# Latent attention: probabilities normalised on GpSimd, scores in two passes from stacked key halves, queries doubled by DMA

### What is the reference?

```python
def latent_attention(x, latents):              # x: context (8, 64, 256); latents: (8, 512, 256)
    xn, zn = layer_norm(x), layer_norm(latents)
    q = (zn @ Wq).reshape(b, Nz, 8, 64).transpose(0, 2, 1, 3)
    kv_in = concatenate([xn, zn], axis=1)      # 512 + 64 = 576 keys
    k, v = heads_of(kv_in @ Wk), heads_of(kv_in @ Wv)
    alphas = softmax(einsum('bhqd,bhfd->bhqf', q * 64 ** -0.5, k))
    return einsum('bhqf,bhfd->bhqd', alphas, v) -> rows @ Wout
```

### Which lines change?

The queries' high and low parts lie in one tile per head that fills all 128 rows with the same 64 rows twice; VectorE and ScalarE write one half, eight DMAs per batch copy it to the other. The keys' high part lies in one row half and the low part in the other. A product of the low queries with these keys and one of the high queries with them, accumulated, give the scores in two passes (with them the low x low product, which was left out before). The projections go queries, keys, values instead of values, queries, keys. GpSimd multiplies the tile by the reciprocal; VectorE only makes the reciprocal, always behind the next tile's maximum except for the last tile. The rows to which the attention is added are loaded into the output tile, in place of a tile of their own. The core of the diff:

```diff
@@ -1016,22 +1016,17 @@
         affine = sb("c_affine", [P, 4, C])
         wscale = sb("c_wscale", [P, 3])
         ones = sb("c_ones", [P, P])
-        ctx_k_hi = sb("c_ctx_k_hi", [P, CH, B * S], F32R)
-        ctx_k_lo = sb("c_ctx_k_lo", [P, CH, B * S], F32R)
+        ctx_k = sb("c_ctx_k", [P, H, B * S], F32R)
         ctx_v = sb("c_ctx_v", [S, B, INNER])
         xz = sb("c_xz", [P, T, D])
-        xr = sb("c_xr", [P, T, D])
         z0 = sb("c_z0", [P, T, D])
         z1 = xz
         zt = sb("c_zt", [P, C, N])
         z_hi = sb("c_z_hi", [P, C, N], F32R)
         z_lo = sb("c_z_lo", [P, C, N], F32R)
-        q_hi = [sb(f"c_q_hi{e}", [P, CH, N], F32R) for e in range(2)]
-        q_lo = [sb(f"c_q_lo{e}", [P, CH, N], F32R) for e in range(2)]
-
-        k_hi = sb("c_k_hi", [P, CH, F], F32R)
-        k_lo = sb("c_k_lo", [P, CH, F], F32R)
+        q_parts = sb("c_q_parts", [P, 2, H, N], F32R)
+        k_parts = sb("c_k_parts", [P, H, F], F32R)
         v_rows = sb("c_v_rows", [P, T, INNER])
         v_ctx = sb("c_v_ctx", [S, INNER])
         probs = [sb(f"c_probs{e}", [P, T, F]) for e in range(2)]
@@ -1057,23 +1052,27 @@
         var_x, rs_x, r3_done = sig("c_var_x", 1), sig("c_rs_x", 1), sig("c_r3", 1)
         zhi_done, zlo_done = sig("c_zhi", 1), sig("c_zlo", 1)
         proj_done, proj_act, proj_dve = sig("c_proj", 14), sig("c_proj_act", 14), sig("c_proj_dve", 8)
-        vctx_done, kctx_done = sig("c_vctx", 1), sig("c_kctx", 2)
+        vctx_done, kctx_done = sig("c_vctx", 1), sig("c_kctx", 1)
         score_done, max_done, exp_done = sig("c_score", 32), sig("c_max", 32), sig("c_exp", 32, 2)
         inv_done, norm_done = sig("c_inv", 32), sig("c_norm", 32)
+        twice_in = [sig(f"c_twice_in{c}", 32) for c in range(CH)]
         turned, ev_act, ev_dve = sig("c_turned", 40, 10), sig("c_ev_act", 24, 2), sig("c_ev_dve", 16, 2)
         av_done, heads_done = sig("c_av", 4, 4), sig("c_heads", 4, 1)
         wout_done, x3_done = sig("c_wout", 2), sig("c_x3", 2, 2)
         ft_done, f_hi, f_lo = sig("c_ft", 2), sig("c_fhi", 2), sig("c_flo", 2, 2)
         ff_done, y_done, kept = sig("c_ff", 2), sig("c_y", 2, 4), sig("c_kept", 16, 16)
         SETUP_DVE, SETUP_ACT = 12 + CH, 7 + CH + B
+
+        halves = ((0, slice(0, 64), slice(64, 128)), (1, slice(64, 128), slice(0, 64)))
+        HI, LO = 0, 1
         dve_own, pool_own = sig("c_dve_own"), sig("c_pool_own")
         block = own.enter_context(nc.Block())
         w_raw = {"wq": probs[0][:, :, :].rearrange("p a b -> p (a b)")[:, 0:C * INNER].rearrange("p (c n) -> p c n", c=C),
                  "wk": probs[1][:, :, :].rearrange("p a b -> p (a b)")[:, 0:C * INNER].rearrange("p (c n) -> p c n", c=C),
                  "wv": probs_t[0][:, 0:2, :]}
-        ctx_rows, lin_rows = xr[:, :, :], x3[:, 0:2, :]
-        tern_rows, above, ctx_norm = [heads[:, a:b, :].rearrange("p a b -> p (a b)").rearrange("p (t d) -> p t d", d=D)
+        lin_rows = x3[:, 0:2, :]
+        tern_rows, above, ctx_rows = [heads[:, a:b, :].rearrange("p a b -> p (a b)").rearrange("p (t d) -> p t d", d=D)
                                       for a, b in ((0, 1), (1, 2), (2, 4))]
         ctx_zt = probs_t[1][:, 0:C, :]
         MEDIA_W, MEDIA_B, LAT_W, LAT_B = range(4)
@@ -1116,8 +1115,15 @@
             def rows_through(j):
-                sp.wait_ge(x3_done.sem, x3_done.at(j, 0))
-                sp.dma_start(xr[:, :, :], x2_dram[bass.ds(j * N, N), :].rearrange("(t p) d -> p t d", p=P)).then_inc(xr_in.sem, 16)
+                sp.wait_ge(kept.sem, kept.at(j, 0))
+                sp.dma_start(x3[:, :, :], x2_dram[bass.ds(j * N, N), :].rearrange("(t p) d -> p t d", p=P)).then_inc(xr_in.sem, 16)
+
+            def queries_twice(j):
+
+                for c in range(CH):
+                    sp.wait_ge(proj_dve.sem, proj_dve.at(j, c + 1))
+                    for e, on, other in halves:
+                        sp.dma_start(q_parts[other, :, 2 * c + e, :].bitcast(F32), q_parts[on, :, 2 * c + e, :].bitcast(F32)).then_inc(twice_in[c].sem, 16)
             def store(j):
                 sp.wait_ge(y_done.sem, y_done.at(j, 2))
@@ -1125,9 +1131,11 @@
             sp.wait_ge(s_dve.sem, SETUP_DVE)
+            queries_twice(0)
             with sp.Fori(0, B - 1) as i:
                 rows_through(i)
                 load_z(i + 1)
+                queries_twice(i + 1)
                 store(i)
             rows_through(B - 1)
             store(B - 1)
@@ -1154,24 +1162,20 @@
             first = Chain(pool, pool_own.sem)
             rsqrt(first, var_z, rs_z, 0, 1, 0)
             rsqrt(first, var_z, rs_z, 0, 2, 1)
-            pool.wait_ge(rs_z.sem, rs_z.at(0, 2))
-            for e in range(2):
-                for q in (q_hi[e], q_lo[e]):
-                    chain.wait()
-
-                    chain.link(pool.memset(q[64 * (1 - e):64 * (1 - e) + 64, :, :].bitcast(U32), 0))
             def values_of_context(j):
                 wait_apart(pool, av_done.sem, av_done.at(j, 0), passed.sem)
-                for dst, src in ((k_hi, ctx_k_hi), (k_lo, ctx_k_lo)):
-                    pool.tensor_copy(dst[:, :, N:F], src[:, :, bass.ds(j * S, S)]).then_inc(kctx_done.sem, 1)
+                pool.tensor_copy(k_parts[:, :, N:F], ctx_k[:, :, bass.ds(j * S, S)]).then_inc(kctx_done.sem, 1)
                 pool.tensor_copy(v_ctx[:, :], ctx_v[:, bass.ds(j, 1), :].rearrange("p a n -> p (a n)")).then_inc(vctx_done.sem, 1)
             def turn(j, more, chain):
-                if more:
-                    rsqrt(chain, var_z, rs_z, j + 1, 1, 0)
-                    rsqrt(chain, var_z, rs_z, j + 1, 2, 1)
+                for k in range(H * T):
+                    wait_apart(pool, inv_done.sem, inv_done.at(j, k + 1), passed.sem)
+                    p = probs[k // T % 2][:, k % T, :]
+                    pool.tensor_scalar(p, p, inv[:, k:k + 1], None, ALU.mult).then_inc(norm_done.sem, 1)
+                    if more and k + 1 in (4 * T, 6 * T):
+                        rsqrt(chain, var_z, rs_z, j + 1, k // T // 2, k // T // 2 - 1)
                 if more:
                     values_of_context(j + 1)
                 rsqrt(chain, var_x, rs_x, j, 1, 2)
@@ -1225,19 +1229,17 @@
                     pe.wait_ge(zlo_done.sem, zlo_done.at(j, 1))
                 for u in range(first, last_one + 1):
-                    if 6 <= u < 10:
-                        pe.wait_ge(proj_act.sem, proj_act.at(j, u - 4 + 1))
-                    elif u >= 10:
-                        pe.wait_ge(proj_dve.sem, proj_dve.at(j, u - 10 + 1))
+                    if u >= 6:
+                        pe.wait_ge(proj_dve.sem, proj_dve.at(j, u - 4 - 2 + 1))
                     o = pool4[u % 4]
                     for d in range(C):
-                        if u >= 6:
-                            name, c = ("wq", u - 6) if u < 10 else ("wk", u - 10)
+                        if u < 10:
+                            name, c = ("wq", u - 2) if u < 6 else ("wk", u - 6)
                             cols = slice(c * P, (c + 1) * P)
                             last = three_pass(pe, o, w_hi[name][:, d, cols], w_lo[name][:, d, cols],
                                               z_hi[:, d, :], z_lo[:, d, :], d == 0, d == C - 1)
                         else:
-                            cols = slice((u - 2) * P, (u - 1) * P)
+                            cols = slice((u - 10) * P, (u - 9) * P)
                             last = three_pass(pe, o, z_hi[:, d, cols], z_lo[:, d, cols],
                                               w_hi["wv"][:, d, :], w_lo["wv"][:, d, :], d == 0, d == C - 1)
                     last.then_inc(proj_done.sem, 1)
@@ -1246,12 +1248,13 @@
                 k = T * hh + t
                 if k >= 2:
                     pe.wait_ge(exp_done.sem, exp_done.at(j, k + 1 - 2))
-                c, e = hh // 2, hh % 2
                 cols = slice(t * P, (t + 1) * P)
+                if t == 0 and hh % 2 == 0:
+                    pe.wait_ge(twice_in[hh // 2].sem, twice_in[hh // 2].at(j, 32))
                 for half in range(2):
-                    keys = slice(half * F // 2, (half + 1) * F // 2)
-                    last = three_pass(pe, score_v[k % 2][:, half, :], q_hi[e][:, c, cols], q_lo[e][:, c, cols],
-                                      k_hi[:, c, keys], k_lo[:, c, keys], True, True)
+                    o, keys = score_v[k % 2][:, half, :], k_parts[:, hh, half * F // 2:(half + 1) * F // 2]
+                    pe.matmul(o, q_parts[:, LO, hh, cols], keys, start=True, stop=False)
+                    last = pe.matmul(o, q_parts[:, HI, hh, cols], keys, start=False, stop=True)
                 last.then_inc(score_done.sem, 1)
             def turn_probs(j, hh, fc):
@@ -1370,9 +1373,9 @@
                 attend(i, True)
                 project(i + 1, 2, 5)
                 out_product(i, True)
-                project(i + 1, 6, 11)
+                project(i + 1, 6, 9)
                 ternary_rows(i)
-                project(i + 1, 12, 13)
```

(64 more changed lines are left out.)

### Where does the old version spend its time?

One profiled execution on the slowest core, in us unless ns is written; L12 is line 12 of the kernel. 1 busy time (PEld: TensorE's weight loads), 2 busy tenths in 40 slices (PEclk: granted clock), 3 DMA queues, 4 the chain that ended last, 5 costly groups with the idle time before them and its releaser, 6 DMA issues. The chain is left out here.

```text
span 2332.7 us, 42050 instructions
## 1 busy us (share of the span) xinstructions
PE 2080.3 (89%) x14854; PEld 1731.0 (74%) x14854; DVE 1752.0 (75%) x5180; ACT 749.6 (32%) x1431; POOL 429.0 (18%) x438
## 2 busy tenths in 40 slices
PE   5658999999999999999999996899899899889987
PEld 4447788888888889888888885666676666767675
DVE  5755887798788888888889885586685858676684
ACT  4434022112211222012211220454554545454452
POOL 4323133212331133113311331100000000000000
PEclk9877999999999999999999998999999999999999
DMA  5450000000000000000000001000000000000000
GB/s 162 165 180 12 8 7 13 13 7 7 13 13 9 8 10 13 13 7 7 13 13 7 7 10 64 18 2 27 0 27 0 27 16 11 27 0 27 0 19 10
DMA packets 51147, 57.97 MB, mean 25 GB/s; under 512 B 4001, under 2 KB 46241, under 8 KB 51105
## 3 DMA queue, kind: packets, MB, share of 16 engines
q1 hardware_dynamic: 48928, 53.23, 7.1%
q10 hardware_dynamic: 2176, 4.19, 0.5%
HBM read 40.64 MB, written 16.78 MB: 25 GB/s over the span
## 5 line engine op out<-in xcount | busy, mean ns | idle before, releaser
L740 PE MATMUL b_bank<-key_up,key_rows 128*128 128x256 f32 x2048 | 452.4, 380 | 0.0
L740 PEld LDWEIGHTS b_bank<-key_up,key_rows 128*128 128x128 f32 x2048 | 388.1, 191 | 58.0 <-issue 7.2
L731 PE MATMUL b_bank<-b_weigh_v,b_hot_u 128*128 128x64 f16 x4096 | 250.5, 252 | 53.3 <-DVE key_rows L944 51.0
L56 PE MATMUL b_bank<-b_x_hi,b_key_lo 128*128 128x256 f32 x1024 | 290.7, 284 | 0.0
L731 PEld LDWEIGHTS b_bank<-b_weigh_v,b_hot_u 128*128 128x128 f16 x4096 | 241.9, 127 | 61.0 <-DVE b_weigh_v L933 58.0
L57 PE MATMUL b_bank<-b_x_lo,b_key_hi 128*128 128x256 f32 x1024 | 285.9, 279 | 0.0
L58 PE MATMUL b_bank<-b_x_hi,b_key_hi 128*128 128x256 f32 x1024 | 285.5, 279 | 0.0
L805 ACT ACTIVATE key_rows<-b_bank 128x512 f32<-128x512 f32 x256 | 153.3, 599 | 289.6 <-PE b_bank L58 289.6
L1450 ACT ACTIVATE c_probs<-c_score,c_nmax 128x576 f32<-128x576 f32 x256 | 189.0, 740 | 175.4 <-DVE c_nmax L1562 171.1
L800 ACT ACTIVATE b_expo<-b_delta 128x64 f32<-128x64 f32 x32 | 8.2, 257 | 670.9 <-DVE b_coords L871 670.8
L1562 DVE TENSOR_REDUCE c_nmax<-c_score 128x1 f32<-128x576 f32 x256 | 188.0, 753 | 24.5 <-PE c_score L58 24.0
(11 more groups left out here) (220 smaller groups left out, 3759.6 us busy)
## 6 DMA issues: line engine op xcount, KB each, us to landing
a_xa<-in_x_dram SPq DMA_DIRECT2D x8, 512.0 KB, 3.5
a_xr<-in_x_dram SPq DMA_DIRECT2D x8, 512.0 KB, 4.8
key_rows<-in_L_ffn_key_in_dram SPq DMA_DIRECT2D x8, 512.0 KB, 4.8
key_up<-in_L_ffn_key_out_dram SPq DMA_DIRECT2D x8, 512.0 KB, 5.8
x_rows<-a_x SPq DMA_DIRECT2D x8, 512.0 KB, 3.5
x_norm_t<-a_xt ACTq DMA_DIRECT2D x8, 512.0 KB, 2.8
b_x_raw<-x_norm_t SPq DMA_DIRECT2D x16, 256.0 KB, 2.7
b_x_rows<-x_rows SPq DMA_DIRECT2D x16, 256.0 KB, 2.6
```

Source lines behind the costliest of these rows:

```text
L56: pe.matmul(out, w_lo, x_hi, start=start, stop=False)
L731: last = pe.matmul(o, hot_u[h][:, m, :], weigh_v[h][:, m, k, :, :], start=(k == 0), stop=(k == 1))
L740: last = pe.matmul(up_b[t][:, 0:D], gated[:, v, t * P:(t + 1) * P], key_up[:, v, :], start=(v == 0), stop=(v == NV - 1))
```

### What were the times without the change?

| what | value |
| --- | --- |
| median of the timed runs | 2332.93 us |
| the profiled execution's own time, and its span | 2334.46 us, 2332.7 us |
| granted TensorE clock, mean over the span | 0.971 |
| one batch of the latent block (start of its first copy of values to the next batch's) | 104.2 us (1582.02 to 1686.22) |
| busy in 104.4 us from 1582.00: PE, PEld, DVE, ACT, POOL | 94.07, 70.94, 74.66, 53.41, 5.09 us |
| negated maximum of a 128x576 tile on DVE | 753 ns, x256 |
| exponentials of a tile on ACT | 740 ns, x256 |
| reciprocal of a tile's sums on DVE | 155 ns |
| normalisation of a tile on DVE | 521 ns, x256 |

### Faster or slower?

The changed kernel takes 2392.93 us, the median of 4 runs (2391.74 to 2395.95), against 2332.48 us before on the same chip (2331.31 to 2334.82). The profiled execution has a span of 2393.8 us at a mean granted clock of 0.951, where it was 0.971 before.

A forecast was written before the change was run, and what follows sets the result against it. TensorE was taken to bind the latent stage. Per batch, boundaries add 6.1 us, the last head 0.8, ternary transposes 1; savings are 3.9, 1.6 and 0.5: plus 1.9, plus 15 over eight, so 2347 us, range 2300 to 2385.

The forecast's parts named there:

- latency at the heads' boundaries: Latent stage, four heads a batch without a value product: transposes wait for the last normalised tile, plus 1.5 us each, 6.1 a batch.
- The rival of the prediction: Latent stage: multiply near the copy's price, VectorE starts maxima earlier, most passes gained, 2290 us; chance of faster 0.32.
- the multiply was taken at 1.2 us: GpSimd's multiply of a 576-column tile: 0.7 to 1.7 us scaled from the profile's rows, taken as 1.2.
- The prediction's own sum at 1.7: Whole kernel, if GpSimd's multiply takes 1.7 us: plus 35 us, instead of plus 15.
- The first head of a batch: Latent stage, start of each batch: the first head saves 0.5 us.
- the last multiply: Head's boundary: next maximum 0.75 us, reciprocal 0.15, hops about 0.2, one multiply 1.2; 3.25 us from first scores to transposes.
- The gain of the two passes: Latent stage: two of six passes dropped per query tile, 0.27 us a tile, 8.5 a batch, about 68 if nothing intervenes.
- The ternary transposes: With keys' and values' products swapped, they meet the normalised rows about 1 us too early: plus 1 us a batch.
- The doubling DMAs, hidden: Doubling the queries by DMA has some 20 us of TensorE work to hide behind.

### Why was the prediction wrong?

**The main cause is the multiply on GpSimd.** It takes 1.73 us for a 128x576 tile where VectorE took 0.52. With the normalisation put back on VectorE, in its old order, and all the rest of the change kept, the kernel took 2314.4 us against 2392.9: 78.5 us. With GpSimd's multiply and the new order of the reciprocals alone added to the kernel before, it took 2431.1 us against 2334.5. That it is the multiply's length is shown by a run in which GpSimd multiplies only half of the columns, in 1.01 us, with the order as changed: 2337.5 us.

**That latency at the heads' boundaries, and not VectorE's load, decides: right.** TensorE waited 11.1 us a batch for normalised tiles, in five waits, where it had hardly waited for them. VectorE was freed of 0.52 us a tile, and that bought nothing, since it was not the limit. The rival of the prediction, that the multiply is near a copy's price and most passes are gained at 2290 us, is ruled out by the 1.73 us.

**The step that failed first: the multiply was taken at 1.2 us.** The profile had an f32 scalar operation of 512 columns on GpSimd at 1.50 us and a copy at 0.61; the prediction scaled both to 576 columns, 0.7 to 1.7, and took 1.2, the middle. The like operation was the one to take: 1.50 x 576 / 512 = 1.69, measured 1.73. The prediction's own sum at 1.7 was plus 35 us, which is 2368 us. The changed kernel held at full clock, its waits filled with matmuls whose results nobody reads, took 2366.0 us.

**The term that was missing: TensorE's clock.** The sum had no price for what TensorE's new waits do to its own clock. The granted clock was 1.00 before over 650 us of the stage and 0.94 after. The longest slow stretch is 9.4 us at 0.50; it follows the first tiles of a batch, where TensorE had been busy for 2.81 of 5.10 us. Filling the waits brought the clock to 1.00 and the time from 2392.9 to 2366.0 us: 27 of the 60 us lost. The two failings together span the gap: 2347 to 2366 is the multiply's length at full clock, 2366 to 2393 the clock. That the first part fits the sum so closely is in part luck, since two of its terms were off by 0.6 us a batch or more and in opposite ways: the first head and the gain of the passes, below.

**The first head of a batch was priced too low.** The prediction gave it one boundary less 0.5 us, plus 1.0 us at a multiply of 1.2 and plus 1.5 at 1.7. At full clock it is plus 2.1 us, from 7.66 to 9.79 between its first scores and its transposes: four multiplies stand in a row there.

**A step that was right by luck: "the last multiply" as the chain.** The prediction counted the maximum, the reciprocal and one multiply at a boundary, 3.25 us from the next head's first scores to the transposes with a multiply of 1.2, and so 3.75 with one of 1.7; the trace shows 3.75. But at 1.73 us three multiplies stand in a row, because the reciprocal of a head's tile 1 comes behind the maximum of tile 2, whose scores TensorE makes only after the transposes. The two chains come out equal at that length, 8.0 us from one head's transposes to the next's. With a multiply of 1.0 us, GpSimd idles 1.38 us before the last one, and the single chain is seen alone, 7.31 us. Moving two reciprocals of a head ahead of the maxima, with the multiply as long as ever, gained 25 us (2367.9 us).

**The gain of the two passes: near the sum in the changed kernel, but only because the multiply is late there.** Two passes fewer at 0.13 us are 8.5 us a batch; the prediction let 0.55 us be saved in seven heads between a head's transposes and the next head's first scores, 3.9 us. At full clock these stretches fell from 5.27 to 4.28 us in heads without a value product (5.17 to 4.28 in the first) and from 4.54 to 4.31 in those with one: 4.5 us over the seven. With the normalisation on VectorE the 5.27 us stay 5.27: the passes saved turn into waits of TensorE for ScalarE's exponentials, for the chunk copies out of PSUM and for normalised tiles, and with 1.5 us a batch for the ternary rows they take back 5.9 of the 8.5 us. There the two passes, the doubled queries and the rest together were worth 18.6 us, where 68 us is what the passes weigh.

**The ternary transposes, plus 1 us a batch: near,** with 1.5 us of wait in each batch shown. **The doubling DMAs, hidden: held by the traces.** 64 of them at 256 KB land in a median of 4.8 us, and no wait of TensorE for them is among its rows.

How much of the 78.5 us goes to the clock and how much to the length by itself isn't fully separated. The filling matmuls take TensorE's time too: from the seventh head's transposes to the last one's it is 8.42 us with them (1778.29 to 1786.71) and 7.95 us without (1786.81 to 1794.76). So 27 us is a lower bound for what the clock costs.

### What carries over to other kernels?

Price work that moves to another engine by that engine's row for the like operation, not by its cheapest row, and follow the slower instruction through the program order of each engine that feeds it: here one reciprocal behind one maximum put three slow multiplies in series. Work is free on an idle engine only while nobody waits for its last piece. Where a change makes TensorE wait in a stretch that was dense, add a term for the clock, read the granted clock of the stretch, and test it by filling the waits.

### What did the runs show of the hardware that was not expected?

- GpSimd's multiply of an f32 tile by one scalar per partition takes 1.73 us at 576 columns and 1.01 us at 288: 0.72 us for 288 columns, 2.5 ns a column, and 0.29 us besides. The Trainium skill, page "GPSIMD Engine Reference", section "Engine selection", has one-input work at roughly line rate against VectorE; here it is 3.3 times VectorE's 0.52 us, and the measurement decides.
- 440 extra matmuls made the kernel 27 us faster; the granted clock went from 0.94 to 1.00 over 650 us of the stage. TensorE's waits before its clock fell were short, 2.6 us and less in the batch shown.
- VectorE's normalisation of the next batch's rows slowed down while GpSimd multiplied: from 409 to 616 ns. The two rows are groups of VectorE from 1600 to 2250 us, before and after:

```profile
L1499 DVE TENSOR_SCALAR c_z<-c_xz,c_mean_var,c_rstd 128x256 f32<-128x256 f32 x24 | 8.3, 409 | 0.0
```

```profile
L1504 DVE TENSOR_SCALAR c_z<-c_xz,c_mean_var,c_rstd 128x256 f32<-128x256 f32 x24 | 13.3, 616 | 0.1
```

The same operation on the rows of the sum, at a time when GpSimd does not multiply, stayed at 410 ns, and with the normalisation of the tiles back on VectorE the slowed one took 406 ns again. The Trainium skill, page "SBUF — State Buffer", section "Who interferes with whom", says that such an operation of VectorE can block against GpSimd's; the trace agrees. It stands beside a value product, and in four batches three of these operations are on the chain that ended last:

```profile
1877.28 1.95 DVE c_z L1504 x3
```

The boundary behind them takes 8.03 us (1880.05 to 1888.08), as long as elsewhere, so no run shows what the slowing costs.
